# Moving the shifted scores of a batch behind the next batch's maxima, in a cross-attention and mixture-of-experts kernel

## The edit

`shifted_scores(b - 1)` now runs inside step b, after `scores(b)`, once the maxima of batch b have been read from the banks. `scores(b + 1)` waits for the exponentials of batch b - 1. `weigh_values`, `project_o`, `turn_x1` and `route` each move to one step later. K keeps three batches instead of two (`k_pair`). The values are projected into the second half of K's bank, no longer into the bank that the queries use, so `project_v(b)` waits until ScalarE has taken K of batch b + 1 out of that bank, and `project_k` until it has taken the values. VectorE weighs before it shifts the queries. The first two steps are written out, the filler transposes of the last step (`keep_busy`) are gone, and the work of the last batch is placed between the first expert tiles in a new order. The parts left out of the diff are the size of `k_pair`, the place of one call on GpSimd, and waits of the sorting and of the first expert tiles.

```diff
@@ -38,6 +38,7 @@
     STRIPS = P // STRIP
     PAIR = STRIP // HD
     RECORDS = 3
+    K_RING = 3
     AHEAD = 6
     FIRST = 10
     EARLY = 3
...
@@ -184,7 +185,7 @@
         scores_all = psum("scores_all", [P, STRIPS * 512])
         banks = [scores_all[:, 512 * j:512 * (j + 1)] for j in range(STRIPS)] + [psum(f"bank{i}", [P, 512]) for i in range(4, 8)]
         S_BANK, U_BANK, K_BANK, M_BANK, V_BANK = banks[0:4], banks[4], banks[5], banks[6], banks[7]
-        H_BANK, Y_BANK = (banks[0:2], banks[4:6]), banks[2:4]
+        H_BANK, Y_BANK = ((banks[5], banks[0]), (banks[1], banks[4])), banks[2:4]
 
         records = nc.dram_tensor("records", [NTOK, 2 * D], F32).ap()
 
@@ -219,7 +220,8 @@
         BEFORE = [sum(packed(t) for t in range(s)) for s in range(SLOTS)]
 
         STAGES = ((0, FIRST, FIRST), (FIRST, NB, 13))
-        RANKS, IDS = (V_BANK[:, D + P:], M_BANK), (V_BANK, M_BANK)
+        RANKS, IDS = (M_BANK[:, D + P:], M_BANK), (V_BANK, M_BANK)
+        LOGITS = [(V_BANK if b < NB - 3 else M_BANK)[:, D:D + E] for b in range(NB)]
 
         def live(b):
             return 0 <= b < NB
...
@@ -484,15 +487,13 @@
                     pool.wait_ge(sm["x1_done"], 2 * EARLY)
                     for s in range(EARLY):
                         gather(s)
-                if live(b - 2):
-                    normalize_x1(b - 2)
+                if live(b - 3):
+                    normalize_x1(b - 3)
                 if live(b + 1):
                     own_queries(b + 1)
-                if b == FIRST + 4:
-                    code_early_slots()
                 add_bo(b)
-            normalize_x1(NB - 2)
-            normalize_x1(NB - 1)
+            for b in range(NB - 3, NB):
+                normalize_x1(b)
             place_rows(1)
             pool.wait_ge(sm["gather_ready"], 1)
             wait_records(NB)
@@ -522,22 +523,21 @@
 
             def take_logits(b):
                 act.wait_ge(sm["logits_ready"], b + 1)
-                bank = (V_BANK if b < NB - 3 else K_BANK if b < NB - 1 else M_BANK)[:, D:D + E]
-                a.copy(logits[:, b], bank).then_inc(sm["logits_taken"], 1)
+                a.copy(logits[:, b], LOGITS[b]).then_inc(sm["logits_taken"], 1)
 
             def take_k(b):
                 act.wait_ge(sm["k_ready"], b + 1)
-                wait_for(act, "st_ready", b - 1)
+                wait_for(act, "st_ready", b + 1 - K_RING)
                 for c in range(KC):
                     for i in range(PAIR):
-                        ins = a.activation(k_pair[:, b % 2, c, i], K_BANK[:, P * c:P * (c + 1)], ACT.Identity,
+                        ins = a.activation(k_pair[:, b % K_RING, c, i], K_BANK[:, P * c:P * (c + 1)], ACT.Identity,
                                            scale=own[:, i:i + 1], bias=bk_pair[:, i, c:c + 1])
                 ins.then_inc(sm["k_taken"], 1)
 
             def take_v(b):
                 act.wait_ge(sm["v_ready"], b + 1)
                 wait_for(act, "av_ready", b - 1)
-                ins = a.copy(v_ones[:, b % 2, :, 0], V_BANK[:, 0:D].rearrange("p (h d) -> p h d", d=HD))
+                ins = a.copy(v_ones[:, b % 2, :, 0], K_BANK[:, D:2 * D].rearrange("p (h d) -> p h d", d=HD))
                 ins.then_inc(sm["v_taken"], 1)
 
             def take_xT(b):
@@ -553,7 +553,6 @@
 
             def take_x2T(b):
                 act.wait_ge(sm["x2T_ready"], b + 1)
-                wait_for(act, "xT_ready", b + 6)
                 wait_for(act, "logits_ready", b)
                 a.copy(x2T[:], M_BANK[:, 0:D].rearrange("p (c s) -> p c s", c=KC)).then_inc(sm["x2T_taken"], 1)
 
@@ -572,11 +571,19 @@
             take_k(0)
             act.wait_ge(sm["bq_in"], 16)
             take_q(0)
-            act.wait_ge(sm["consts_pool"], 3)
-            take_v(0)
             take_xT(1)
             take_k(1)
             take_q(1)
+            act.wait_ge(sm["consts_pool"], 3)
+            take_v(0)
+            take_xT(2)
+            take_k(2)
+            take_q(2)
+            exps(0)
+            take_v(1)
+            take_xT(3)
+            take_q(3)
+
             def gelu(s, half, reg):
                 e = nc.s_assert_within(a.snap(reg), 0, E - 1)
                 if s >= 2 and half == 0:
@@ -603,49 +610,46 @@
                 act.wait_ge(sm["xeT_ready"], s + 1)
                 a.copy(xeT[:, s % 2], V_BANK[:, 0:D].rearrange("p (c s) -> p c s", c=KC)).then_inc(sm["xeT_taken"], 1)
 
-            for b in range(NB):
-                if b == 1:
-                    take_q(2)
-                    take_xT(3)
+            for b in range(2, NB):
                 if b == FIRST + 5:
                     act.wait_ge(sm["ids_ready"], 1)
                     a.copy(ids[:, 0:EARLY], IDS[0][:, 0:EARLY]).then_inc(sm["ids_taken"], 1)
-                if live(b - 3):
-                    take_logits(b - 3)
+                if live(b - 4):
+                    take_logits(b - 4)
+                if live(b + 2):
+                    take_xT(b + 2)
+                if live(b + 1):
+                    take_k(b + 1)
+                exps(b - 1)
+                take_v(b)
+                if live(b + 2):
+                    take_q(b + 2)
                 if b == FIRST + 3:
+                    act.wait_ge(sm["x2T_ready"], b - 2)
                     act.wait_ge(sm["rank_ready"], 1)
                     a.copy(early_ranks[:], RANKS[0][:, 0:(FIRST + 1) * E]).then_inc(sm["rank_saved"], 1)
-                if live(b + 1) and b > 0:
-                    take_k(b + 1)
-                    take_v(b + 1)
-                exps(b)
-                if b == 0:
-                    take_v(1)
-                    take_xT(2)
-                elif live(b + 2):
-                    take_q(b + 2)
-                if live(b - 2) and b < NB - 1:
-                    take_x2T(b - 2)
-                if live(b + 3) and b > 0:
-                    take_xT(b + 3)
-
+                if live(b - 3):
+                    take_x2T(b - 3)
+
+            take_logits(NB - 4)
+            exps(NB - 1)
             a.activation(warm[:], minus_half[:], ACT.Gelu)
             take_x2T(NB - 3)
             take_xe(0)
             take_xe(1)
-            take_logits(NB - 3)
-            take_x2T(NB - 2)
             act.wait_ge(sm["bias_in"], 16 * 3)
             with nc.scalar.register("slot_expert_act") as reg:
                 act.wait_ge(sm["slots_done"], 1)
                 a.reg_load(reg, slot_e_i[0:1, 0:1])
                 gelu(0, 0, reg)
+                take_logits(NB - 3)
+                gelu(0, 1, reg)
+                take_x2T(NB - 2)
                 take_logits(NB - 2)
-                take_x2T(NB - 1)
-                gelu(0, 1, reg)
-                take_logits(NB - 1)
                 a.reg_load(reg, slot_e_i[0:1, 1:2])
                 gelu(1, 0, reg)
+                take_x2T(NB - 1)
+                take_logits(NB - 1)
                 gelu(1, 1, reg)
                 take_xe(2)
                 a.reg_load(reg, slot_e_i[0:1, 2:3])
@@ -919,30 +923,33 @@
                                        in1=ids_pad[:, first:last], op0=ALU.add, op1=ALU.add).then_inc(sm["scatter_ready"], 1)
 
             for b in range(NB):
+                if b == FIRST + 4:
+                    find_places(0, early_ranks)
                 maxima(b)
                 if b == 0:
                     stats_x(3)
-                if b == FIRST + 4:
-                    place_rows(0, 0, FIRST // 2)
+                if b == FIRST + 3:
+                    choose(0)
+                if live(b - 2):
+                    weigh(b - 2)
                 shift_queries(b)
                 if b == 0:
                     dve.wait_ge(sm["bv_ready"], 1)
                     dve.wait_ge(sm["bias_in"], 16 * 3)
                     v.tensor_tensor(bo_all[:], U_BANK[:, 0:D], bo_sb[:], ALU.add).then_inc(sm["bo_done"], 1)
-                if live(b - 1):
-                    weigh(b - 1)
                 if live(b + 4):
                     stats_x(b + 4)
-                if b == FIRST + 2:
-                    choose(0)
-                if b == FIRST + 3:
-                    find_places(0, early_ranks)
+                if b == FIRST + 4:
+                    place_rows(0, 0, FIRST // 2)
+                if live(b - 2):
+                    residual(b - 2)
+                    stats_x1(b - 2)
                 if b == FIRST + 4:
                     place_rows(0, FIRST // 2, FIRST)
                     choose_tokens(0)
-                if live(b - 1):
-                    residual(b - 1)
-                    stats_x1(b - 1)
+            weigh(NB - 2)
+            residual(NB - 2)
+            stats_x1(NB - 2)
             keep_used()
             spread_ids(0)
             weigh(NB - 1)
@@ -1028,17 +1035,15 @@
             def scores(b):
                 pe.wait_ge(sm["q_taken"], b + 1)
                 pe.wait_ge(sm["k_taken"], b + 1)
-                wait_for(pe, "exp_done", b)
+                if b == 1:
```

(153 more changed lines are left out.)

## What the kernel has to compute

```python
def xattn(query, key, value):                 # query = layernorm(x), key = value = ctx
    Q, K, V = query @ Wq.T + bq, key @ Wk.T + bk, value @ Wv.T + bv     # split in 16 heads of 16
    energy = einsum('bhqd,bhkd->bhqk', Q, K) / sqrt(16)
    attn = softmax(energy, axis=-1)
    return einsum('bhqk,bhkd->bhqd', attn, V) @ Wo.T + bo
def ffn(x):                                   # x = layernorm(x1)
    expert_id = argmax(x @ wr + br, axis=-1)
    h = gelu(einsum('bsh,ehf->ebsf', x, w1) + b1)
    y = einsum('ebsf,efh->ebsh', h, w2) + b2
    return y of each token's own expert
x = x + xattn(layernorm(x), ctx, ctx)
x = x + ffn(layernorm(x))
```

## The kernel as it stood

| | before |
|---|---|
| time, median of 3 | 315.82 us (315.77 to 316.47) |
| the profiled execution, its own time | 316.34 us |
| its span | 314.6 us |
| TensorE matmul busy | 294.4 us (94%) |
| VectorE busy | 157.3 us (50%) |
| ScalarE busy | 132.1 us (42%) |
| GpSimd busy | 151.8 us (48%) |
| granted TensorE clock, whole span | 0.996 |

### One profiled run, no edit

One profiled execution on the slowest core, in us unless ns is written; L12 is line 12 of the kernel. 1 busy time (PEld: TensorE's weight loads), 2 busy tenths in 40 slices (PEclk: granted clock), 3 DMA queues, 4 the chain that ended last, 5 costly groups with the idle time before them and its releaser, 6 DMA issues. The chain is left out here.

```text
span 314.6 us, 8491 instructions
## 1 busy us (share of the span) xinstructions
PE 294.4 (94%) x2967; PEld 245.9 (78%) x2967; DVE 157.3 (50%) x364; ACT 132.1 (42%) x369; POOL 151.8 (48%) x397
## 2 busy tenths in 40 slices
PE   6899999999999999987999899999999999999990
PEld 6687777887877788855889789899999968685870
DVE  2648778777887778987455224311121122222300
ACT  2555556665555565545252052222222234242520
POOL 5788766777677764668523732222222310111111
PEclk9999999999999999999999999999999999999998
DMA  6993555454431001084154996646575669696200
GB/s 170 325 344 122 171 169 168 142 180 121 138 130 38 32 7 35 33 292 146 35 168 154 374 357 203 225 140 212 183 260 144 233 227 320 201 370 198 97 19 9
DMA packets 31433, 54.21 MB, mean 172 GB/s; under 512 B 2973, under 2 KB 21535, under 8 KB 31264
## 3 DMA queue, kind: packets, MB, share of 16 engines
q1 hardware_dynamic: 27840, 46.15, 43.7%
q0 software_dynamic: 2560, 7.34, 7.6%
q10 hardware_dynamic: 992, 0.17, 0.4%
HBM read 47.37 MB, written 6.82 MB: 172 GB/s over the span
## 5 line engine op out<-in xcount | busy, mean ns | idle before, releaser
L1307 PE MATMUL scores_all<-w_sb,hT 128*128 (+1 forms) x320 | 73.1, 381 | 0.7 <-issue 0.7
L458 POOL DMA_INDIRECT out<-y_sb,scatter_i x20 | 20.3, 1014 | 98.0 <-DVE y_sb L984 97.1
L1307 PEld LDWEIGHTS scores_all<-w_sb,hT 128*128 128x128 f32 (+1 forms) x320 | 56.5, 182 | 10.9 <-issue 1.7
L586 ACT ACTIVATE hT<-bank,b_sb 128x128 f32<-128x128 f32 x80 | 23.0, 368 | 40.1 <-PE bank L1268 39.7
L717 DVE TENSOR_REDUCE peaks<-scores_all 128x16 f32<-128x2048 f32 x16 | 36.6, 2289 | 0.4 <-PE scores_all L1035 0.2
L551 ACT ACTIVATE probsT<-scores_all 128x2048 f32<-128x2048 f32 x16 | 30.1, 1880 | 14.4 <-PE scores_all L1117 14.4
L1268 PE MATMUL bank<-xeT,w_slot 128*128 128x128 f32 x256 | 30.4, 276 | 1.0 <-issue 0.6
L1268 PEld LDWEIGHTS bank<-xeT,w_slot 128*128 128x128 f32 x256 | 29.8, 192 | 1.6 <-issue 1.2
L955 DVE COPY xeT<-bank 128x256 f32<-128x256 f32 x17 | 7.2, 423 | 47.4 <-PE bank L1253 47.4
L533 ACT ACTIVATE k_pair<-bank,bk_pair,own 128x128 f32<-128x128 f32 x64 | 24.1, 457 | 14.1 <-PE bank L1078 14.1
L984 DVE TENSOR_TENSOR y_sb<-gathered,scores_all 128x256 f32<-128x256 f32 x20 | 8.4, 420 | 42.0 <-PE scores_all L1307 31.3
(11 more groups left out here) (204 smaller groups left out, 536.8 us busy)
## 6 DMA issues: line engine op xcount, KB each, us to landing
w_slot<-in_w SPq DMA_DIRECT2D x16, 1024.0 KB, 6.2
w_sb<-in_w SPq DMA_DIRECT2D x8, 1024.0 KB, 6.0
probsT<-in_w SPq DMA_DIRECT2D x7, 1024.0 KB, 6.4
records<-record SPq DMA_DIRECT2D x16, 256.0 KB, 2.4
w_attn<-in_w SPq DMA_DIRECT2D x3, 1024.0 KB, 5.5
gathered<-in_x SPq DMA_DIRECT2D x3, 512.0 KB, 7.9
gathered<-in_ctxT SPq DMA_DIRECT2D x3, 512.0 KB, 7.5
b_sb<-in_b SPq DMA_DIRECT2D x1, 1024.0 KB, 9.3
```

The lines of the kernel that those rows point to most:

```text
L458: g.indirect_dma_start(out=out[:, :], out_offset=bass.IndirectOffsetOnAxis(ap=scatter_i[:, item:item + 1], axis=0), in_=y_sb[:, s % Y_RING ...
L586: ins = a.activation(hT[:, s % 2, c], H_BANK[s % 2][c // 4][:, P * (c % 4):P * (c % 4 + 1)], ACT.Gelu, bias=b1_sb[:, bass.ds(e * FC + c, 1)])
L1307: ins = t.matmul(Y_BANK[s % 2][0:rows, 0:D], hT[:, s % 2, c, 0:rows], w2_flat[:, bass.ds(e * (FC * D) + c * D, D)], start=(c == 0), stop=( ...
```

## A guess before measuring

TensorE was taken to fill nearly all of a steady step; -0.2 (shifted scores' wait) + 2.5 (steady step) + 1.5 (sorting) - 2 (last step's idle, fillers) gives about 2 us lost: 317.6 us, range 312.5 to 320.5.

## Timing with the edit

The edit cost 2.6% of the run time.

The changed kernel is slower: the ratio of its time to that of before is 1.0262, with a 95% interval of 1.0227 to 1.0297. The profiled execution took 324.86 us with a span of 323.0 us, against 316.34 and 314.6 us.

The account below looks back on a forecast made before the run.

Parts of the forecast that it names:

- the steady step: Attention step: the values' wait in K's bank lengthens it from 8.47 to 8.7 us, 2.5 us lost over 11 steps.
- the end of attention: Last attention step: its idle time and the removed fillers are given back, some 2 us gained.
- The head: First attention steps: less work brings the last batch's scores about 3 us forward; the work returns among the first expert tiles.
- The sorting on VectorE: Steps 13 and 14: sorting now stands before the maxima or the weighing, costing 1 to 2 us.
- The rival that fell: the clock: End of attention: TensorE's halved granted clock is a large part of the loss; fillers would save well over 2 us.

## Review

### Why the prediction had the direction and missed the size

The prediction said slower, by about 2 us (317.6 us, range 312.5 to 320.5). The changed kernel took 323.9 and 324.9 us, 2.6% more than before, outside the range. That the direction came right is in part luck: of the 2.5 us that the prediction put on the steady step hardly any was there, and at the end of attention, where half of the loss arose, it forecast a gain.

**Main cause.** The change puts each batch's norm transpose and router one step later, so at the end of attention they fall into steps 14 and 15, where GpSimd names slots and gathers, and among the first expert tiles. TensorE takes its instructions in order and stands behind each late input. Between 120 and 170 us TensorE is without work for 12.0 us, against 5.2 us before, with nearly equal busy time over the whole span (294.8 and 294.4 us). Three waits for GpSimd's normalized records make 6.7 us of it (2.17, 2.51 and 2.04 us), one for ScalarE's copy of the gathered rows 2.15 us. With them the second rank count, which releases the gathers of most expert tiles, starts at 169.30 instead of 160.82 us, 8.48 us later. What follows it lasts 153.7 and 153.8 us, and the span is 8.4 us longer. A further 1.2 us of the idle time lies in the first 40 us (5.8 against 4.5 us), where TensorE waits 1.6 us for ScalarE's copies in the newly written first steps.

**What shows it.** Three changes of order in the changed kernel, and nothing else, brought more than half of it back: GpSimd normalizing batches 11 and 12 before it names slots and gathers, the last weighing of values ahead of the first gathered rows, and the work between the first expert tiles in its old order, with the last output projection directly behind the first half tile. With the first two, the rank count stood at 166.09 us and the ratio to before was 1.0115; with all three 163.77 us and 1.0085. The rank count shows 5.5 of the 8.5 us returned, the ratios 1.8 of 2.6%, the times 4.6 of 8.3 us (319.8 against 324.4 us; the kernel before, timed again beside these, was itself 1.0 to 1.4 us above its first 316.1 us). What the third change adds to the first two is clear at the rank count alone, for the times differ by 0.9 us and their ratios' intervals overlap. Either of the first two alone changed nothing that could be measured (ratios 1.0231 and 1.0206). With GpSimd's order alone, the time that the waits gave up was spent at a wait of 1.57 us for VectorE's choice of tokens and, about 3.1 us, at a halved clock. The same GpSimd order made the kernel before 0.9% slower, so the waits that it removes belong to the change and are not an old loss.

**The steady step: direction right, size too large.** The prediction put the step at 8.7 us, since the values' projection would wait in K's bank, and the loss at 2.5 us over 11 steps. The new wait for K in its bank was found as described, 0.36 us, but the step is 8.49 against 8.47 us. The term that was mis-sized is the cost of the matmul groups behind that wait: values, output, queries and a transpose were put at 3.2 us, by costs of 0.96 to 1.0 us a group read off the old order, and take 3.03 us (72.11 to 75.14), since output and queries cost only 0.86 and 0.89 us where they stand now. The whole term is 0.2 us over 11 steps, not 2.5.

**The head: the lead right, its price left out.** The prediction had the first steps, with less work in them, bring attention forward by about 3 us, and the work come back among the first expert tiles. The lead was 3.18 us at the scores of batch 13 (117.59 against 120.77). It consists of 4.4 us less work and 1.2 us more idle time, and the prediction had put nothing down for such idle time. The work came back behind the scores of the last batch (23.35 against 19.20 us busy), as it said. At those scores themselves the lead was gone (138.21 against 137.83 us).

**The sorting on VectorE: too small.** For the sorting that now stands before the maxima or the weighing, 1 to 2 us was forecast for steps 13 and 14; they took 20.62 us instead of 17.06, 3.56 us more. The waits for VectorE were 1.02 us (the weighed output behind the choice of experts) and 0.98 us (the maxima behind the finding of places), as foreseen. The largest, 2.17 us, is for GpSimd, whose queue the prediction did not follow into these steps: it names the early slots, and codes them, before it normalizes the record that TensorE needs. Against these waits, 0.8 us of waits that the kernel before had in this stretch are gone.

**The end of attention: the step that failed.** The prediction gave back some 2 us there, for the idle of the last step and the fillers. The stretch from the scores of batch 15 to the rank count grew by 8.10 us, from 22.99 to 31.09 us. Of this 4.15 us are busy time: the work that the head had put off comes back, fillers of 1.4 us are gone, and a half tile at a lower clock takes 0.9 us more. The other 3.95 us are idle time, 7.74 against 3.79 us: a loss of 4 us in place of a gain of 2. Three things were left out. GpSimd's program puts the three gathers, 140.89 to 144.67 us, ahead of a norm that TensorE now needs in the same step (2.51 us). ScalarE's table load, 1.28 us from 152.70, used to lie under the last weighing; with the weighing moved behind it, TensorE waits 2.15 us for the copy after it. And the last batch's chain from output projection to transposed record lasts 5.4 to 5.5 us in every version, so a delay of that projection is paid nearly in full at the rank count: it started at 160.37 instead of 151.66 us.

On that table load the Trainium skill, page "ScalarE: Activation LUTs", section "What ACT_TABLE_LOAD costs", gives about 1283 ns for the load and about 1380 ns more for a drain. The trace agrees with the first figure and shows no drain of that size here: the exponentials end at 152.68 us, the load runs from 152.70 to 153.98, and the next activation starts at 153.99.

**The rival that fell: the clock.** TensorE's granted clock dropped to 0.50 (1.2 instead of 2.4 GHz) from about 167 to 171 us. With filler transposes in the four long waits it stayed at 1.00, and the kernel still took 324.0 to 325.0 us: TensorE then waited 0.8 us for VectorE before the rank count. In the kernel with only GpSimd's order changed the low clock did cost time, about 3.1 us, so it took back a part of what that order saves, though it does not make the loss of the changed kernel.

**What stays open.** With all three orders mended the rank count is still 2.95 us later than before. Up to that mark TensorE is idle for 13.8 us there against 10.3 us before, with 0.5 us less busy time. Of the 3.5 us, 1.6 us lie ahead of the scores of batch 13, 1.2 us between the scores of 13 and 15, and 0.7 us behind them. Waits of 1.57 us for VectorE's choice of tokens (0.27 us before) and of about 1 us twice behind its sorting remain. No kernel was run that mends the head, that leaves GpSimd's order as it is and mends the other two, or that moves back only `code_early_slots`, which took 1.5 us ahead of the norm of batch 11; nor were fillers added to the mended kernel.

### What to carry to other kernels

The price of a deeper software pipeline lay at its two ends here, not in its steady step. Before adding a step of lag, follow every engine's program through the first steps and the last two or three and list what stands ahead of each input that now comes a step later. Where a stage ends in a serial decision that releases the next one (here the rank count), its start time is the number to forecast, and mending one wait ahead of it may show nothing until the next one is mended too. A stretch's length mixes work with waiting: compare TensorE's idle time between the same marks.

### What was unexpected of the hardware

The granted clock fell to its lower level in a stretch that had become thin, but while TensorE was busy again, and not always at the same place. Windows of the changed kernel:

```profile
167.00:168.00 1.00, 1.00 (x9) 1.00 (x8) 0.22 (x2) 0.17 (x1) 0.00 (x0) 0.64 0.41 139
168.00:169.00 1.00, 1.00 (x7) 1.00 (x6) 0.86 (x5) 0.00 (x0) 0.00 (x0) 0.50 0.59 156
```

There it cost nothing, as the fillers showed. With only GpSimd's order changed, two such dips lay where TensorE was needed: the shifted scores took 2.09 us instead of 1.17 and the last weighing of values 1.94 instead of 1.08, and the two stretches around them were 3.1 us longer. Ahead of these dips TensorE had waited 1.57 and 2.16 us. The mean granted clock of single executions was 0.962 to 0.991 in the four of the changed kernel and 0.993 to 0.997 in the four with filler transposes in its waits. Four executions are few to call it shown that fillers keep the clock up from one execution to the next.
